# Feed-forward in a two-layer perceiver: GpSimd normalises three of the eight inner tiles

### What is the reference?

```python
def bitlinear(x, w, b):
    dqx = act_quant_fake(x)      # scale = 127 / max|row|; round(x * scale), clip, / scale
    dqw = weight_quant_fake(w)   # w to -1, 0 or 1, times mean|w|
    return jnp.einsum('btd,hd->bth', dqx, dqw) + b
h = layernorm(x, ln1_g, ln1_b)
h = bitlinear(h, w1, b1)               # 256 -> 1024
h = jax.nn.gelu(h, approximate=False)
h = layernorm(h, ln2_g, ln2_b)         # over 1024: (h - mu) * rstd * g + b
h = bitlinear(h, w2, b2)               # 1024 -> 256
x = x + h
```

### What was edited?

Three of the eight inner tiles (3, 6 and 7) are normalised by POOL, in three instructions each (subtract the mean and multiply by rstd; multiply by g; add b), placed behind POOL's additions of the bias. DVE no longer issues `gain` and `shift` for these tiles; its `largest` waits for POOL's third instruction instead. The other steps of DVE and the orders of PE and ACT stay as they were.

```diff
+    def normalised(t):
+        return 2 * SPLIT + TT + 3 * (POOL_TILES.index(t) + 1)
...
+    POOL_TILES = (3, 6, 7)
+    VECTOR_TILES = [t for t in range(TT) if t not in POOL_TILES]
...
         for t in range(TT):
             pool.tensor_tensor(c.x_tok[:, t, :], c.x_tok[:, t, :], weights.bias2[:], ALU.add).then_inc(pool_done, 1)
+        for t in POOL_TILES:
+            pool.wait_ge(norm.chain, norm.STEPS * (3 + t // HALF))
+            step = normalised(t) - 3
+            pool.tensor_scalar(hid[:, t, :], hid[:, t, :], c.mean_var[:, t, 0:1], c.rstd[:, t:t + 1],
+                               ALU.subtract, ALU.mult).then_inc(pool_done, 1)
+            pool.wait_ge(pool_done, step + 1)
+            pool.tensor_tensor(hid[:, t, :], hid[:, t, :], weights.g2[:], ALU.mult).then_inc(pool_done, 1)
+            pool.wait_ge(pool_done, step + 2)
+            pool.tensor_tensor(hid[:, t, :], hid[:, t, :], weights.b2n[:], ALU.add).then_inc(pool_done, 1)
...
         def shift(t):
-            dve.wait_ge(norm.gained, t + 1)
+            dve.wait_ge(norm.gained, VECTOR_TILES.index(t) + 1)
...
         def largest(t):
-            dve.wait_ge(norm.shifted, TT + t + 1)
+            if t in POOL_TILES:
+                dve.wait_ge(pool_done, normalised(t))
+            else:
+                dve.wait_ge(norm.shifted, TT + VECTOR_TILES.index(t) + 1)
...
         def pair_of_tiles(group):
             for step in (gain, shift, largest):
                 for t in GROUPS[group]:
-                    step(t)
+                    if step == largest or t in VECTOR_TILES:
+                        step(t)
             norm.scales(dve, 1, GROUPS[group], 2 + group)
...
         pair_of_tiles(3)
-        gain(7)
         add(4)
-        shift(7)
         add(5)
         largest(7)
```

### What does the profiler show before the change?

One profiled execution on the slowest core, in us unless ns is written; L12 is line 12 of the kernel. 1 busy time (PEld: TensorE's weight loads), 2 busy tenths in 40 slices (PEclk: granted clock), 3 DMA queues, 4 the chain that ended last, 5 costly groups with the idle time before them and its releaser, 6 DMA issues.

```text
span 793.3 us, 19448 instructions
## 1 busy us (share of the span) xinstructions
PE 725.1 (91%) x7676; PEld 534.0 (67%) x7678; DVE 532.5 (67%) x1193; ACT 404.0 (51%) x1030; POOL 271.1 (34%) x333
## 2 busy tenths in 40 slices
PE   9899999999999997999888999989988889998997
PEld 4688888757877786856755667666455454656786
DVE  4487877734665553599964888886859945257666
ACT  3467866543333332065666777774346653344553
POOL 4647778172211410040025556621023201500451
PEclk9899999999999999999999999999999999999999
DMA  5321113021000201011301111340000000000011
GB/s 169 120 69 29 28 43 135 1 67 47 26 25 25 83 2 55 1 41 57 116 14 28 43 42 42 108 141 1 1 1 2 2 1 2 21 2 2 27 33 53
DMA packets 26050, 33.74 MB, mean 43 GB/s; under 512 B 3809, under 2 KB 17265, under 8 KB 25970
## 3 DMA queue, kind: packets, MB, share of 16 engines
q1 hardware_dynamic: 25970, 32.63, 13.4%
HBM read 31.55 MB, written 1.05 MB: 41 GB/s over the span
## 4 chain that ended last, share of the span: by engine, by line
PE 62%; DVE 15%; ACT 15%; issue 4%; POOL 2%; DMA 1%; DVEq 0%; SPq 0%; ACTq 0%; POOLq 0%
ACT L1p L980 8%; PE psum L1341 6%; PE psum L72 5%; PE psum L73 4%; PE psum L74 4%; PE psum L1312 4%; PE psum L413 4%; PE psum L517 3%; PE psum L892 3%; PE psum L882 3%; PE psum L2016 3%; PE psum L905 2%; PE psum L1326 2%; PE psum L1367 2%; DVE L1nm L1014 2%
## 5 line engine op out<-in xcount | busy, mean ns | idle before, releaser
L980 ACT ACTIVATE L0p<-psum,L0nm 128x256 f32<-128x256 f32 x128 | 59.0, 473 | 43.5 <-DVE L0nm L1014 43.5
L980 ACT ACTIVATE L1p<-psum,L1nm 128x256 f32<-128x256 f32 x128 | 59.0, 473 | 32.2 <-DVE L1nm L1014 32.2
L1014 DVE TENSOR_REDUCE L1nm<-psum 128x1 f32<-128x256 f32 (+1 forms) x96 | 42.9, 503 | 6.4 <-PE psum L882 6.3
L1535 DVE TENSOR_REDUCE a_nm<-psum 128x8 f32<-128x512 f32 x16 | 11.0, 686 | 53.3 <-PE psum L1375 53.3
L1014 DVE TENSOR_REDUCE L0nm<-psum 128x1 f32<-128x256 f32 (+1 forms) x96 | 42.9, 502 | 1.9 <-PE psum L882 1.9
L2599 DVE SCALAR_TENSOR_TENSOR x_tok<-psum,m_prob,x_tok 128x256 f32<-128x256 f32 x64 | 26.9, 474 | 13.1 <-PE psum L74 13.1
L1266 POOL TENSOR_TENSOR a_w_high<-ahead_ctx,ones 128x512 fp32r<-128x512 f32 x7 | 9.1, 1294 | 75.1 <-DMA ahead_ctx<-in_L_attn_pos 75.1
L1341 PEld LDWEIGHTS psum<-ahead_ctx,a_xp 128*128 128x128 f32 x256 | 29.2, 192 | 6.3 <-issue 3.2
L892 PE MATMUL psum<-identity,L0p 128*128 128x128 f32 x256 | 33.2, 273 | 0.0
L892 PE MATMUL psum<-identity,L1p 128*128 128x128 f32 x256 | 33.2, 273 | 0.0
L80 PE MATMUL psum<-ones_bf 128*128 128x512 bf16 x130 | 31.9, 401 | 1.0 <-POOL ones_bf L164 1.0
(11 more groups left out here) (353 smaller groups left out, 2249.1 us busy)
## 6 DMA issues: line engine op xcount, KB each, us to landing
L0ctx<-in_ctx SPq DMA_DIRECT2D x16, 256.0 KB, 2.6
ahead_ctx<-in_ctx SPq DMA_DIRECT2D x16, 256.0 KB, 2.7
L1ctx<-in_ctx SPq DMA_DIRECT2D x16, 256.0 KB, 2.6
ahead_ctx<-in_L_attn_w SPq DMA_DIRECT2D x8, 385.5 KB, 3.0
f_raw<-in_w_t SPq DMA_DIRECT2D x8, 256.0 KB, 3.3
x_tok<-in_x SPq DMA_DIRECT2D x2, 512.0 KB, 4.6
a_wo<-in_L_attn_out_kernel SPq DMA_DIRECT2D x1, 1024.0 KB, 7.0
m_up_raw<-in_L_ffn_W SPq DMA_DIRECT2D x8, 128.0 KB, 2.3
```

The lines of the kernel that those rows point to most:

```text
L980: ins = act.activation(probs[slot][:, i, :], c.psum[:, i, 0:NKV], ACT.Exp, bias=neg_max[:, slot, i:i + 1], accum_out=row_sum[:, slot, i:i ...
L1014: dve.tensor_reduce(neg_max[:, n % 2, low:high], c.psum[:, low:high, 0:NKV], AX.X, ALU.max, negate=True).then_inc(max_done, 1)
```

### How long did it take before?

| what | value |
| --- | --- |
| median of 3 runs | 798.1 us (795.49 to 799.11) |
| the profiled execution's own time | 795.12 us |
| its span in the profile | 793.3 us |
| PE busy | 725.1 us (91%) |
| DVE busy | 532.5 us (67%) |
| ACT busy | 404.0 us (51%) |
| POOL busy | 271.1 us (34%) |
| chain that ended last | PE 62%, DVE 15%, ACT 15%, issue 4%, POOL 2% |

### What was expected?

The prediction took the chain of waits to run through PE and ACT, not DVE. From 798.1 us it took off 0 us for DVE's saved passes and added 0.2 us for POOL's company: 798.3 us, range 794.8 to 801.4 us.

### What happened to the run time?

New time over old: 1.0073, so slower.

| | before | after |
| --- | --- | --- |
| median of 7 runs | 795.88 us (795.11 to 799.71) | 802.02 us (799.45 to 805.5) |
| ratio, 95% interval | | 1.0073 [1.0047, 1.0099] |
| the profiled execution's own time | 795.12 us | 803.71 us |
| its span | 793.3 us | 801.9 us |

What follows compares the result with a forecast made beforehand.

Steps and rivals of the forecast that it cites:

- POOL's company: Third group: its small tensor_scalars on DVE may wait for POOL's passes on tile 7; cost put at 0.2 us.
- The chain runs through PE and ACT: Where the change acts, waits run through PE and ACT, not DVE; about 0.9 us spare at the third group.
- Taking work off DVE removes about 0 us.: Six DVE passes, 7.4 us in all, come off, but the gain ends in waits for PE: about 0 us.
- POOL does not become the bound.: On POOL a tile takes 6 to 7 us; tiles 3, 6 and 7 are normalised before DVE's maxima.
- The strongest way to the other side: Third group's two tensor_scalars each wait out a whole pass, similarly the first group: about 803 us; slower by over 0.5%: 0.14.
- The range: Whole kernel: 794.8 to 801.4 us, mostly the spread of the runs before (795.49 to 799.11).
- The likeliest time: Whole kernel: 798.3 us, from 798.1 us before, minus 0, plus 0.2 us; within 0.5% had chance 0.77.

### Why was the prediction wrong: it priced POOL's company by one kind of instruction?

The main cause, stated outright: POOL's passes hold up DVE's instructions that run beside them, by 5.9 us up to the scales of the third group (tiles 4 and 5). DVE had been 0.9 us ahead of ACT there and now ends 2.9 us behind, and PE's longer idle time then costs 1.5 us of clock. The stretch below is the time from the first of PE's 20 filler matmuls to the start of the block's last `add`: 40.36 us before, 44.86 us after, each in one profiled execution. With POOL's nine passes alone taken out (tiles 3, 6 and 7 then stay unnormalised) the stretch went back to 40.35 us and the kernel to 796.24 us (ratio to before 0.9992); with the passes kept but worked on a tile that nobody reads it lost at least as much (805.08 us, ratio 1.0103), of which some is a memset that this kernel has in addition.

- **"The chain runs through PE and ACT, and DVE has about 0.9 us to spare at the third group."** Right, and it decided how costs add. With POOL on tile 3 alone DVE came about 1.1 us late, of which the slack took 0.9: the stretch grew by 0.26 us. With tiles 6 and 7 alone DVE came 2.7 us late and ACT waited 1.8 us.
- **"Taking work off DVE removes about 0 us."** Right. Without POOL's passes DVE had six passes fewer and the stretch was 40.35 us against 40.36.
- **"POOL does not become the bound."** Right for whole passes, though by luck: a tensor_scalar pass was put at 1.0 us and took 3.8, and 5.9 for tile 3. A tile took 8.6 to 10.8 us, not 6 to 7. DVE still never waited for a result: its maximum of tile 7 began at 408.05 us, behind an addition that PE released. When the passes were cut into quarters POOL was late, and DVE waited 2.7 to 3.5 us for each tile.
- **"A cost can come from POOL's company; I put 0.2 us on this."** This is the step that failed: the kind of delay was named, its size was far too small and one of its two kinds of victim was left out. I let only the small tensor_scalars of the third group be hit. They were, by 0.6 us there. But `shift`, a scalar_tensor_tensor with two inputs in SBUF, is hit as well: one took 3.38 us instead of 1.28, 2.1 us in the third group, and the first group's two lost 0.8 us. And the first group's small ones lost 0.3 + 2.1 us, which all that DVE does later inherits. Together 0.8 + 0.3 + 2.1 + 2.1 + 0.6 = 5.9 us; minus the two passes saved by then, 2.4 us, plus 0.3 us for a single tile's steps that wait for one another, DVE is 3.8 us late, and 2.9 us past its slack. DVE's busy time agrees: six passes of 1.24 us less make 7.4 us, and it fell by 1.5. The first group's delay was not seen at PE directly: ACT waited 4.3 us for those scales (1.1 us before), but PE was running its filler matmuls, and its turns followed them at 373.60 us without a wait.
- **The clock was not in the sum.** PE's hole of 4.1 us was followed by turns and products at 0.66 and 0.55 of the clock, 1.5 us. With the hole filled by 12 matmuls the clock stayed at 1.00 and the stretch was 43.33 us. The kernel's median, 800.95 us, is too close to the change's 802.02 to show this by itself.
- **"The strongest way to the other side": 803 us, if the small tensor_scalars wait out whole passes.** This was close to what came (802.02 us) and got a chance of 0.14 with its like. Its account was half right: in the first group such an instruction did wait out a pass of 2.35 us; in the third, most of the delay (2.1 of 2.7 us) was that of `shift`. That the total came so close is luck: the 1.5 us of clock were not in it either.
- **The range** stopped at 801.4 us, 0.6 us short of the median. The likeliest time, 798.3 us, started from the 798.1 us of three runs; seven runs of the kernel before gave 795.88. So the 3.7 us by which it missed understate the error in the effect: 0.2 us forecast, 5.8 us measured.

The Trainium skill, page "SBUF — State Buffer", section "Who interferes with whom", states that VectorE (DVE) instructions with two SBUF inputs contend with GpSimd (POOL) instructions that read SBUF, that VectorE's two-port modes (open to tensor_scalar) contend with any GpSimd instruction, that tensor_reduce does not, and that the later one is blocked until the first is done. The traces agree: the tensor_scalar of 2.31 us ended with POOL's pass of 2.35 us, `shift` took 3.38 us, and the reductions beside the same passes kept their 1.20 us. By that rule `shift` belonged in the sum from the start. On the length of the block the traces agree only for POOL's tensor_tensor and memset; its tensor_scalar let DVE go earlier (see the last section).

Not settled: 5.8 us of the kernel's loss stand against 4.5 us in the stretch. The interval (3.7 to 7.9 us) holds both, and I found no other place that moved in step. Behind the stretch the kernel took 385.4 us before and 387.8 us after, but the kernels of the experiments spread there from 383.6 to 387.6 us whatever they changed.

### What carries over to other kernels?

Before handing elementwise work from DVE to POOL, list what DVE runs at those moments: if it is passes with two SBUF inputs or small tensor_scalars, what was saved can come back as longer instructions (5.9 of 7.4 us here), and it shows as duration, not as idle time. Put such work where DVE reduces (1.20 us as ever beside POOL's passes) or adds from PSUM (0.88 us for two, as before), and not ahead of a point where another engine has under a microsecond of slack; smaller POOL pieces shorten each collision but let POOL wait more often. Add up the delays from the first collision on, subtract the slack once, and then ask what the longer hole does to TensorE's clock.

### What did the runs show of the hardware that I had not expected?

- POOL's tensor_scalar with two per-row operands (subtract, then mult) took 3.78 us over 128x1024 with little beside it, against 1.99 us over 128x2048 for one with a per-row operand and a constant before the change.
- It held DVE up only early on. Begun at 394.26 us and 3.78 us long, it let DVE's `f_back`, begun at 394.65, end at 395.47, and in the four traces with this collision `f_back` ended 1.20 to 1.22 us after POOL's start. A 128x2 tensor_scalar of DVE begun 0.10 us after that start was not held (0.17 us), nor was `gain`, with its two SBUF inputs, begun over 1 us after the one for tile 6 (2.46 us for two). The tensor_tensor passes and the memset held DVE until their own end.
- The delay goes both ways and stands in the durations of both engines. POOL's tensor_scalar for tile 3, issued 0.07 us after one of DVE's passes began, took 5.91 us instead of 3.78.
- A memset on POOL, which reads nothing, also held up a 128x4 tensor_scalar of DVE, to 1.54 us from 0.65.
- Behind a hole of 4.1 us the granted clock fell at once, to 0.66; behind one of 3.0 us it stayed at 1.00 and fell to 0.66 some 12 us later, after shorter holes (1.1 and 0.7 us) behind which it had stayed at 1.00 in the kernel before.
